# Third layer: where GpSimd adds the last beta row to the kept input rows

**Profile.** How to read it: one execution, slowest core, us unless ns; L and a number is a source line. 1 busy time by engine, 2 the same in 40 slices (tenths; PEclk the granted TensorE clock), 3 DMA queues, 4 the chain that set the end, 5 groups by cost and what they waited for, 6 DMA issues and landing times.

```text
span 374.7 us, 5367 instructions; the slowest of 8 cores (367.8 to 374.7 us)
## 1 busy us (share of the span) xinstructions
PE 312.4 (83%) x1776; PEld 216.2 (58%) x1776; DVE 295.9 (79%) x766; ACT 218.4 (58%) x346; POOL 213.2 (57%) x299
## 2 busy tenths in 40 slices
PE   0345899879899669999699966999869899899996
PEld 0333688627547557765565755785446486354485
DVE  4767788899899998979899999886994957865521
ACT  1393559469374347678638434767743853755842
POOL 1372675298715766749960676677998853920000
PEclk9965599999999999999899998999989999999999
DMA  5899700322110000011311000400150000000101
GB/s 153 296 241 283 172 2 3 108 62 56 56 57 2 0 0 1 2 58 56 113 59 57 2 0 0 115 0 0 57 168 0 3 2 0 1 2 0 56 2 56
DMA packets 12843, 21.54 MB, mean 57 GB/s; under 512 B 1424, under 2 KB 9744, under 8 KB 12688
## 3 DMA queue, kind: packets, MB, share of 16 engines
q1 hardware_dynamic: 12816, 21.21, 19.4%
HBM read 20.15 MB, written 1.05 MB: 57 GB/s over the span
## 4 chain that ended last, share of the span: by engine, by line
PE 19%; DVE 19%; POOL 18%; issue 3%; ACT 2%; DVEq 0%; ACTq 0%; POOLq 0%
POOL h L329 5%; PE work L1227 4%; PE ff L1296 4%; POOL h L330 4%; POOL rstd L304 4%; DVE prob L528 4%; DVE h L561 2%; PE agg L1185 2%; PE ff L1251 2%; PE work L1276 2%; DVE prob L583 2%; DVE junk L439 2%; PE agg L1309 2%; POOL var_e L303 2%; POOL nbr L380 2%
## 5 line engine op out<-in xcount | busy, mean ns | idle before, releaser
L1227 PE MATMUL work<-inT,w1s 128*128 128x512 f16 x384 | 88.0, 380 | 9.4 <-ACT hid L961 7.5
L1185 PE MATMUL agg<-X,prob 128*128 128x257 f32 x288 | 72.3, 407 | 4.7 <-ACT prob L933 4.6
L1251 PE MATMUL ff<-w2s,prob 128*128 128x256 f16 x576 | 69.3, 280 | 8.2 <-DVE prob L583 8.1
L1227 PEld LDWEIGHTS work<-inT,w1s 128*128 128x128 f16 x384 | 35.8, 98 | 59.1 <-ACT hid L961 16.9
L1251 PEld LDWEIGHTS ff<-w2s,prob 128*128 128x128 f16 x576 | 57.0, 101 | 19.5 <-DVE prob L583 11.0
L1185 PEld LDWEIGHTS agg<-X,prob 128*128 128x128 f32 x288 | 57.0, 204 | 15.0 <-ACT prob L933 6.8
L961 ACT ACTIVATE hid<-work,bias1s 128x512 f32<-128x512 f32 x64 | 43.6, 683 | 27.0 <-DVE prob L583 14.8
L583 DVE TENSOR_TENSOR prob<-hid,prob 128x512 f16<-128x512 f32 x64 | 53.2, 846 | 6.3 <-ACT prob L967 5.9
L320 POOL TENSOR_TENSOR prob<-prob,nbr_t 128x512 f32<-128x512 f32 x40 | 48.3, 1231 | 17.1 <-DVE prob L528 17.1
L888 ACT ACTIVATE h<-h,shift,rstd 128x256 f32<-128x256 f32 x48 | 27.4, 593 | 40.9 <-DVE shift L452 40.8
L933 ACT ACTIVATE prob<-prob,s 128x512 f32<-128x512 f32 x48 | 33.5, 716 | 28.4 <-POOL prob L320 26.8
(11 more groups left out here) (133 smaller groups left out, 478.1 us busy)
## 6 DMA issues: line engine op xcount, KB each, us to landing
chunk<-in_w SPq DMA_DIRECT2D x20, 512.0 KB, 3.5
prob<-in_adj SPq DMA_DIRECT2D x8, 512.0 KB, 11.7
row_s<-in_rows SPq DMA_DIRECT2D x1, 1536.0 KB, 21.9
X<-in_x SPq DMA_DIRECT2D x2, 512.0 KB, 5.8
nbr<-in_x SPq DMA_DIRECT2D x1, 1024.0 KB, 7.3
attn_row<-in_attn_rows SPq DMA_DIRECT2D x1, 512.0 KB, 8.4
out<-nbr_t SPq DMA_DIRECT2D x2, 256.0 KB, 2.1
out<-nbr_t SPq DMA_DIRECT2D x4, 128.0 KB, 2.0
```

What stands on the lines that cost most here:

```text
L1185: ins = pe.matmul(sum_bank[half][r][:, 0:D + 1], prob[:, 1 - half, t, r * P:(r + 1) * P], X[:, t, :], start=(t == 0 or bool(near) and t == ...
L1227: ins = pe.matmul(work[k % 2][:, 0:U], w1s[:, slot, i, d, k * P:(k + 1) * P], inT[:, half, j, d], start=(d == 0 and i + j == 0), stop=(d = ...
L1251: ins = pe.matmul(ff[r % 2][:, 0:D], hid[:, k, i, r * P:(r + 1) * P], w2s[:, slot, j, k], start=(k == 0 and i + j == 0), stop=(k == KH - 1 ...
```

**Timings so far.**

- median of 3 runs: 379.01 us (376.99 to 381.62)
- the profiled execution: 376.5 us, span 374.7 us on core 0
- cores: spans of 367.8 to 374.7 us
- TensorE: 312.4 us busy (83%)
- VectorE: 295.9 us busy (79%)
- ScalarE: 218.4 us busy (58%)
- GpSimd: 213.2 us busy (57%)
- chain that ended last: TensorE 19%, VectorE 19%, GpSimd 18%

**Task.**

```python
for l in range(3):
    ...                                   # attention scores, mask, softmax
    agg = jnp.einsum('bij,bjd->bid', attn, x)
    h = layernorm(x + agg, g1[l], beta1[l])
    ff = jax.nn.gelu(h @ W1[l] + b1[l], approximate=False) @ W2[l] + b2[l]
    x = layernorm(h + ff, g2[l], beta2[l])
...
x = x + _L0_gnn_ref(_layernorm(x, axis=-1), adj, ...)    # x: (8, 1024, 256)
x = x + _L0_ffn_ref(_layernorm(x, axis=-1), ...)
```

**Modification.** The eight additions leave the place between the powers of the second half's first norm (six tiles behind the second power, two behind the fourth). They now stand as four tiles behind `add_b2` of half A and four behind `add_b2` of half B, ahead of the powers of the second norm. Their number, their shape and their operands stay.

```diff
+            def add_last_beta(half):
+
+                pool.wait_ge(xin_loaded, 16)
+                for t in range(half * UR, (half + 1) * UR):
+                    step(pool.tensor_tensor(x_in[:, t], x_in[:, t], row_s[:, L - 1, 3], ALU.add))
+
...
                 for r in range(UR):
                     power(0, UR + r, UR + r + 1, B * UR + r + 1)
-                    if l == L - 1 and r % 2:
-
-                        pool.wait_ge(xin_loaded, 16)
-                        for t in range(UR + 2) if r == 1 else range(UR + 2, NT):
-                            step(pool.tensor_tensor(x_in[:, t], x_in[:, t], row_s[:, l, 3], ALU.add))
...
                 for r in range(UR):
                     add_b2(A, r)
+                if l == L - 1:
+                    add_last_beta(0)
                 for r in range(UR):
                     add_b2(B, r)
+                if l == L - 1:
+                    add_last_beta(1)
```

**After the run.** The edit cost 0.9% of the run time.

The kernel with the change takes 380.88 us (median of 9 runs, 380.02 to 382.65), the kernel before on the same chip 377.81 us. The ratio is 1.009 with a 95% interval of 1.0067 to 1.0114: slower by 0.9%, about 3.4 us.

What follows compares the result with a forecast made beforehand. GpSimd was taken to set the pace before the second norm: 260.2 + 1.6 + 18.3 + 6.7 = 286.8 against 283.04 us, 3.8 us less 0.3 us, about 3.5 us more; predicted 382.5 us, range 379.0 to 385.5 us.

Steps and rivals of the forecast that it cites:

- GpSimd sets the pace up to the second norm: Third layer, last aggregation to second norm: GpSimd works without a gap 256.37 to 283.04 us; a later first power delays VectorE and TensorE.
- The additions stood in a hole, and its emptiness is the price: Six additions filled GpSimd's wait for the third tile's statistics, ready at 260.17 us; without them it would wait 3.8 us.
- The size: Second norm's first power at 286.8 against 283.04 us, 3.8 us later; less 0.3 us contention in the hole, about 3.5 us more.
- Contention behind the hole leaves the sum as it is: Behind the hole GpSimd meets the same VectorE operations about a microsecond earlier; residuals stay 18.3 us, additions 6.7 us.
- TensorE takes up the second half's low part at 285.66 us, without idle time: VectorE writes the turned second half's low part at 284.52 us (0.66 us); TensorE takes it up at 285.66 us without idling before.
- The hidden layer's microsecond is taken back: Hidden-layer work behind the fourth power gains about a microsecond, but the queue ahead of the second norm takes it back.
- The way to the other side: About 377.8 us if the first half's earlier hidden-layer start counts and VectorE's and TensorE's slack absorbs the later first power.

**Why the prediction was right.**

The main cause of the slower time: six of GpSimd's eight additions of 128x256 had filled a wait that was there anyway, for VectorE's statistics of the third tile of half B ("the hole"). With them moved out of it GpSimd stands idle there for 3.23 us, all eight additions, 6.7 us in the kernel before, come on top of its other work up to the second norm, and VectorE and TensorE wait for that norm's first power. The start of the second norm moved by 3.1 us (27.46 to 30.56 us behind the power of half B's second tile, below "the second power"), and the end of the core's span behind the second power by 3.0 to 3.3 us on seven cores and 2.4 us on the eighth; the runs give 0.9%, 3.4 us with an interval of 2.5 to 4.3 us.

- **GpSimd sets the pace up to the second norm.** Right. The first power of the second norm came 3.1 us later and so did the end. With the additions left out altogether it came 3.1 us earlier than in the kernel before, and on the five cores whose TensorE had its full clock in the sums so did the end.
- **The additions stood in a hole, and its emptiness is the price.** Right. With four of them put back into the hole and four left directly ahead of the second norm, the kernel took 1.0016 times the time of before (0.9998 to 1.0033). With all eight directly behind the fourth power, outside the hole but far from the second norm, it took 1.0072 times (1.0048 to 1.0097). So the place ahead of the second norm is not what costs.
- **The size.** I had the hole at 3.8 us, less 0.3 us as VectorE's work in it would no longer meet GpSimd's: 3.5 us; the traces give 3.1 us. GpSimd's idle time ahead of the third power was 3.23 us. The 0.3 us is the term that was off: without GpSimd's additions beside it VectorE is half a microsecond faster in the hole. Nearly all of it is one instruction. Its one-element shift behind the second power took 0.67 us beside GpSimd's additions in the kernel before and takes 0.16 us now; what follows it takes as long as before, and moved up. The time of 382.5 us was also high because it stood on 379.0 us for the kernel before, the median of three runs; nine runs give 377.8 us. VectorE in the kernel before and after, core 0:

```profile
256.44 0.67 DVE L452 SCALAR_TENSOR_TENSOR shift<-mv,rstd 128x1 f32<-128x1 f32 x1 [0.63 <-POOL rstd L304]
257.03 1.27 DVE L579 TENSOR_TENSOR inT<-agg,inT 128x512 f16<-128x512 f32 x2
```

```profile
254.76 0.16 DVE L457 SCALAR_TENSOR_TENSOR shift<-mv,rstd 128x1 f32<-128x1 f32 x1 [0.62 <-POOL rstd L304]
254.84 1.31 DVE L584 TENSOR_TENSOR inT<-agg,inT 128x512 f16<-128x512 f32 x2
```

- **Contention behind the hole leaves the sum as it is.** Right, to 0.1 us: I expected 18.3 + 6.7 = 25.0 us for residuals and additions together and the trace has 24.95 us (259.52 to 284.47). The parts changed a lot. Four additions took 5.63 us where VectorE splits weights and hidden values, and the other four 3.13 us where it is idle; before, all eight took 6.7 us. In exchange more of the residual operations fell into the quiet part and went at 0.72 us instead of 1.05 to 1.71 us. With all eight ahead of the residuals the sum was 24.70 us (259.44 to 284.14), so it hardly depends on which of GpSimd's operations meet VectorE's. The Trainium skill, SBUF — State Buffer, section "Who interferes with whom", says that a VectorE instruction with two SBUF inputs contends with a GpSimd instruction that reads SBUF, over ports that they share under an exclusive lock. The traces agree as far as the durations go: VectorE's subtraction that leaves the hidden values' low part takes 0.66 us at the shortest and 1.21 us where GpSimd's residual operations run beside it, and the one-element shift 0.16 and 0.67 us.
- **TensorE takes up the second half's low part at 285.66 us, without idle time.** Misread, though what follows from it holds. At 285.66 us TensorE begins the layer with the high part; it comes to the low part about 1.24 us later, and that had been ready since 285.18 us. So TensorE had about 1.7 us to spare there, an estimate from these rows, which the change used up.
- **The hidden layer's microsecond is taken back.** Right. Counted from the second power TensorE came 1.6 us earlier to the second half's hidden layer and then stood idle for 3.02 us until VectorE's low part was there.
- **The way to the other side**, that VectorE and TensorE absorb the later power, did not happen: VectorE's idle time, 2.85 us, lay in the same wait for GpSimd and only grew, to 7.53 us, and TensorE's 1.7 us were less than the sum of the 1.6 us that it came earlier and the 3.1 us that the low part came later.

**What to carry to other kernels.**

On an engine that works through its queue in order, look at what an operation stands in front of. If it fills a wait for another engine it is free, and moved to a place where the engine is never idle, on an engine whose queue sets the pace, it costs its full duration; the cost of a move is the idle time that it opens, here 3.2 us for 6.7 us of moved work. Fill a hole only as far as it reaches: with four or six additions in a wait of 3.2 us the times lay within 0.2% of each other, but with eight, which made the next powers 1.6 us later, TensorE had no slack left and the kernel took 0.46% more. Read two executions from the last common point ahead of the change, core by core, as spans of different cores differ by more than the change.

**What the runs showed of the hardware.**

- An instruction of VectorE on one element for each partition, 0.16 us alone, took 0.67 us beside GpSimd's 128x256 additions (0.70 to 0.74 us each). It ended at 257.11 us, when the first of the additions ended, so it looks as if the short instruction waited for the long one. In the wait for the third tile's statistics this one instruction was 0.5 us of the path.
- TensorE's granted clock fell after a stretch with waits for VectorE, the longest of 2.29 us, on some cores and not on others that ran the same instructions at the same distances. With the additions left out, three of eight cores had 0.60 to 0.63 and then 0.52 to 0.54 of the full clock in two stretches of 4 us and needed 8.94 to 9.07 us for 63 products that took 7.05 to 7.16 us elsewhere; they ended about 2.2 us later. With eight additions in the wait five of eight did, in the kernel before one of eight. Why a core falls and its neighbour does not stays open.
- What such a fall costs depends on the slack behind it. In the kernel before it cost 0.7 to 0.9 us, with TensorE's waits used up 2.1 to 2.2 us, and where TensorE waits afterwards anyway nothing: with all eight additions ahead of the residuals, core 2 had a granted clock of 0.50 in the four microseconds from 273.20 us, stood idle for 0.74 us where the others stood for 2.7 to 2.8 us, and ended 121.9 us behind its second power, like them (121.8 to 122.0). TensorE there:

```profile
272.96 9.09 PE L1255 MATMUL ff<-w2s,prob 128*128 128x256 f16 x63 [0.31 <-DVE prob L587]
283.87 1.68 PE L1231 MATMUL work<-inT,w1s 128*128 128x512 f16 x7 [0.74 <-DVE inT L583]
```

- A wait for another engine thus also serves as slack against the clock, and what is won by removing it is smaller on the slowest core than on the median one. With the additions left out the gain was 3.1 us on undisturbed cores of one execution, 2.2 us in the mean span of all cores over the runs compared (372.3 to 370.1 us) and 1.0 us in the time of the kernel. That the clock is the whole of the difference is not tried by a run of its own.
